# GpSimd's combine subtractions moved ahead of the experts' first powers, the moments of two batches taken together, and useless products in the last turn

### Which function is being tuned?

```python
h = _L0_tok_ref(x, ...)                       # patches @ W + b, class token, positions
h = h + _L0_attn_ref(_layernorm(h), ...)
h = h + _L0_ffn_ref(_layernorm(h), ...)

# _L0_ffn_ref
logits = einsum('bmd,npd->bmnp', x, phi_n)
D = softmax(logits, axis=1)                   # over tokens: dispatch
C = softmax(logits.reshape(b, m, n * p))      # over slots: combine
Xs = einsum('bmd,bmnp->bnpd', x, D)
hdn = layernorm(Xs) * ln_g + ln_b
hdn = gelu(einsum('bnpd,ndh->bnph', hdn, w1) + b1)
Ys = einsum('bnph,nhd->bnpd', hdn, w2) + b2
Y = einsum('bsd,bms->bmd', Ys, C)
```

### What does the change do?

GpSimd's subtractions for image 6 (`pool_combine(pool, LAST - 1)`) move from behind the third power of the experts to ahead of the first. VectorE takes the statistics and moments of the first two batches (experts 0 to 3 and 4 to 7) before the first norms, norms experts 2 and 3 before it scales pair 0, and takes the third batch (8 to 15) before the loop over the pairs instead of inside its first pass. TensorE does 2, 3 and 5 products of the identity with itself, whose results nobody reads, ahead of three parts of the last turn.

```diff
+        FILLED = {"m.turn2": 2, "a.s2": 3, "m.l0": 5}
...
+                if i == LAST and s in FILLED:
+                    if s == "m.turn2":
+                        pe.wait_ge(v_copied, B)
+                    keep_busy(pe, 4, FILLED[s])
...
-                for n in BATCHES[0]:
-                    dve_expert.stats(dve, n)
-                dve_expert.moments(dve, 0)
-                for n in BATCHES[1][0:2]:
-                    dve_expert.stats(dve, n)
+                for g in range(2):
+                    for n in BATCHES[g]:
+                        dve_expert.stats(dve, n)
+                    dve_expert.moments(dve, g)
                 for n in range(0, 2):
                     dve_expert.norm(dve, n)
                 dve_moe.dispatch(dve, LAST, 2)
+                for n in range(2, 4):
+                    dve_expert.norm(dve, n)
                 dve_expert.turned(dve, 0)
                 dve_moe.dispatch(dve, LAST, 3)
-                for n in range(2, 4):
-                    dve_expert.norm(dve, n)
                 dve_expert.turned(dve, 1)
-                for n in BATCHES[1][2:]:
-                    dve_expert.stats(dve, n)
-                dve_expert.moments(dve, 1)
                 for n in range(4, 8):
                     dve_expert.norm(dve, n)
+                for n in range(GE, STAT_LEAD):
+                    dve_expert.stats(dve, n)
+                dve_expert.moments(dve, 2)
                 dve_expert.ones_columns(dve)
...
-                    if p == 0:
-                        for n in range(GE, STAT_LEAD):
-                            dve_expert.stats(dve, n)
-                        dve_expert.moments(dve, 2)
...
-                pool_rstd_rows(pool, 0)
-                pool_rstd_rows(pool, 1)
-                pool_rstd_rows(pool, 2)
                 pool_combine(pool, LAST - 1)
-                pool_rstd_rows(pool, 3)
+                for g in range(4):
+                    pool_rstd_rows(pool, g)
                 pool_combine(pool, LAST)
```

### What does the profiler show before the change?

The page is one execution under the profiler, slowest core; times in us unless marked ns, Lnnn a source line. Parts: engine busy times, 40 slices in busy tenths (PEclk is TensorE's granted clock), DMA queues, the critical chain, the costliest instruction groups (busy, mean ns, idle before and its releaser), DMA issues.

```text
span 509.2 us, 9995 instructions; the slowest of 8 cores (502.1 to 509.2 us)
## 1 busy us (share of the span) xinstructions
PE 463.7 (91%) x3858; PEld 434.9 (85%) x3858; DVE 331.7 (65%) x880; ACT 233.0 (46%) x584; POOL 90.7 (18%) x110
## 2 busy tenths in 40 slices
PE   5956699999999999999988889699999999999997
PEld 5946579898999989999877888689999898899997
DVE  2574468887888878798785466957547657742421
ACT  1253236577775777757777345133333232334000
POOL 1320011320414204141041001341010110200000
PEclk8895869999999999999989999899999999999999
DMA  8510000070431404012059212399999999979211
GB/s 204 162 48 2 1 1 1 17 252 2 123 145 29 148 1 147 30 48 80 1 160 332 70 31 73 103 312 306 295 304 286 290 293 293 268 242 265 83 49 36
DMA packets 20039, 70.43 MB, mean 138 GB/s; under 512 B 2392, under 2 KB 12744, under 8 KB 15800
## 3 DMA queue, kind: packets, MB, share of 16 engines
q1 hardware_dynamic: 19032, 68.57, 44.4%
q10 hardware_dynamic: 960, 1.22, 1.0%
HBM read 51.08 MB, written 6.08 MB: 112 GB/s over the span
## 4 chain that ended last, share of the span: by engine, by line
PE 78%; DVE 10%; issue 5%; ACT 2%; DMA 2%; POOL 2%; DVEq 0%; POOLq 0%; ACTq 0%
PE ps L1273 11%; PE ps L1367 8%; PE ps L1241 8%; PE ps L724 8%; PE ps L392 7%; PE ps L785 7%; PE ps L1254 4%; PE ps L469 4%; PE ps L505 3%; PE ps L422 3%; PE ps L759 2%; PE ps L433 2%; PE ps L455 2%; PE ps L1223 2%; PE ps L490 2%
## 5 line engine op out<-in xcount | busy, mean ns | idle before, releaser
L1285 ACT ACTIVATE hid<-ps,b1T 128x128 f32<-128x128 f32 x192 | 53.0, 375 | 95.9 <-PE ps L1273 52.6
L1273 PE MATMUL ps<-wbuf,hid 128*128 128x192 f32 x384 | 66.3, 330 | 0.0
L1273 PEld LDWEIGHTS ps<-wbuf,hid 128*128 128x128 f32 x384 | 63.3, 193 | 0.2 <-ACT hid L1285 0.2
L546 ACT ACTIVATE S<-S,mn 99x99 f32<-99x99 f32 x192 | 61.8, 411 | 1.3 <-DVE mn L640 1.3
L1241 PE MATMUL ps<-xs,wbuf 128*128 128x128 f32 x384 | 50.1, 280 | 4.1 <-issue 4.0
L1241 PEld LDWEIGHTS ps<-xs,wbuf 128*128 128x128 f32 x384 | 45.8, 191 | 7.6 <-issue 5.7
L785 PE MATMUL ps<-xn,E 99*128 99x193 f32 x256 | 47.7, 329 | 1.9 <-ACT E L819 1.2
L724 PE MATMUL ps<-xn2T,phiT 96*128 96x198 f32 x256 | 46.7, 338 | 1.9 <-ACT xn2T L513 1.9
L1333 DVE COPY ys<-ps 128x384 f32<-128x384 f32 x32 | 17.9, 558 | 46.5 <-DMA ein<-ys 32.8
L1093 POOL TENSOR_TENSOR Td<-LT,tok_bc 128x396 f32<-128x396 f32 x32 | 33.2, 1065 | 76.2 <-ACT tok_bc L805 76.2
L724 PEld LDWEIGHTS ps<-xn2T,phiT 96*128 96x128 f32 x256 | 43.2, 192 | 2.9 <-ACT xn2T L513 2.3
(11 more groups left out here) (120 smaller groups left out, 791.9 us busy)
## 6 DMA issues: line engine op xcount, KB each, us to landing
wbuf<-in_w SPq DMA_DIRECT2D x32, 1152.0 KB, 10.8
ein<-xs SPq DMA_DIRECT2D x32, 192.0 KB, 2.8
wbuf<-in_xT SPq DMA_DIRECT2D x8, 594.0 KB, 6.2
combine_scratch<-Td SPq DMA_DIRECT2D x6, 792.0 KB, 4.6
CT_all<-combine_scratch SPq DMA_DIRECT2D x6, 792.0 KB, 8.0
ein<-ys SPq DMA_DIRECT2D x24, 193.0 KB, 8.6
cys<-ys SPq DMA_DIRECT2D x8, 193.0 KB, 8.0
out<-h_all SPq DMA_DIRECT2D x8, 148.5 KB
```

Source lines behind the costliest of these rows:

```text
L546: p = act.activation(s, s, ACT.Exp, bias=mn[:, t, n:n + 1], scale=-1.0)
L1273: mm = pe.matmul(ps[:, out_bank(p), u * EMB:(u + 1) * EMB], hid[p % 2][:, u, c, :], ew2[p % NW][:, u, c, :], start=(c == 0), stop=(c == HC ...
L1285: g = act.activation(hid[p % 2][:, u, m, :], ps[:, hidden_bank(p, u), m * 128:(m + 1) * 128], ACT.Gelu, bias=b1T[:, m, 2 * p + u:2 * p + u ...
```

### How fast was the old version?

| | before |
|---|---|
| time, median of 3 | 510.92 us (510.61 to 512.18) |
| time of the profiled execution | 510.98 us |
| its span, slowest core | 509.2 us (cores 502.1 to 509.2) |
| PE busy | 463.7 us (91%) |
| VectorE busy | 331.7 us (65%) |
| ScalarE busy | 233.0 us (46%) |
| GpSimd busy | 90.7 us (18%) |
| chain that ended last | PE 78%, DVE 10%, issue 5% |

### What happened to the run time?

The kernel now needs 1.4% less time.

The changed kernel took 506.59 us (median of 4 runs, 500.14 to 507.5) against 511.55 us (median of 4, 510.61 to 513.68): ratio of the means 0.986, 95% interval 0.982 to 0.991. It is faster, by 5.0 us by the medians and some 7 us by the ratio. Means and ratios leave out executions in which the cores of one die ran at a lower clock, such as one of the kernel before at 579 us. The profiled execution is the quickest of its four runs, 500.14 us, so its span flatters the change; durations inside a stage are what can be compared.

What follows compares the result with a forecast made beforehand. Chains through VectorE and GpSimd were taken to bound TensorE, and the weight stream from 336 us on. Terms: -3.25 - 1.1 + 0.75 - 1.2 = -4.8 us, -4.1 after give-back, so 506.8 us, range 503.8 to 510.2.

Steps and rivals of the forecast that it cites:

- The waits for the norms: Between the last turn and first experts, TensorE's waits of 1.95 and 1.30 us for norms of pairs 4 and 5 go: -3.25 us.
- that wait of 0.45 us: First experts: pair 1's norms no longer need their own wait, 0.45 us, kept as reserve outside the sum.
- The low clock near 320 us: First experts: granted clock 0.94 and 0.91, two outputs took 5.21 us instead of 4.07; saving about 1.1 us.
- The price of the early subtractions: Last turn's tail: first power starts 0.7 us late and the last shift may wait for a subtraction; +0.75 us in all.
- The useless products: Last turn: ten products fit three gaps and keep the clock high, -1.7 us, of which some 1.2 gets through.
- Part given back to the weight stream: From 336 us on, the weight stream keeps DMA full; part of the 4.8 us is given back, leaving -4.1.

### Why the forecast of 506.8 us was right, and which of its terms were mis-sized

**The main cause.** Most of the gain lies in the first four pairs of experts, and it comes from when and how fast VectorE normalizes the experts' rows. From the first expert product to the last spread of the token maxima the kernel before took 27.0 to 27.1 us on all eight cores and the changed one 21.3 to 21.4, which is 5.7 us. Both parts of the reordering count, and VectorE's new order, with the moments early, counts more:

| that stage, us | moments as before | moments early |
|---|---|---|
| subtractions behind the third power | 27.0 to 27.1 | 22.8 to 23.0 |
| subtractions ahead of the first power | 24.5 to 25.1 | 21.3 to 21.4 |

Alone, VectorE's new order gives 4.1 us and the moved subtractions 2.2; together they give 5.7, less than the sum, because once the power is early TensorE no longer waits for the norms themselves, whether four take 1.25 us or 3.78. The table's upper right cell has the ten useless products too, but alone they left the stage at 27.0 to 27.1, and without them the changed kernel still had 21.3 to 21.4. The new order on VectorE was tested as one piece: no run moved the third batch's moments without the second's.

**The waits for the norms: right in kind, too small.** The forecast read TensorE's two waits, 1.95 and 1.30 us, as the saving. Up to the outputs of pairs 1 and 2, counted from the first expert product, the saving is 4.9 us (18.1 against 13.2). Of this 0.9 is already there at the outputs of pair 0, because the rows of pairs 2 and 3 are normalized sooner; the forecast had read that wait of 0.45 us as pair 1's and kept it out of its sum as a reserve. The rest is 4.0 instead of 3.25: with the waits went 0.6 us of the turns themselves. On the slowest core they took 0.55 and 0.90 us apart, the second at half clock (0.42 to 0.47 us for a product instead of 0.27), and 0.82 in one go.

**The low clock near 320 us: right that it goes, priced wrongly.** The forecast took 1.1 us for it, from 24 output products in 5.21 instead of 4.07 us. They did shorten so, but TensorE's next work waits for VectorE, which has a reduction of 3 us and then a copy to do, and that wait grew from 0.9 to 1.2 us. In the kernel before the output products took 5.2 us on the two cores with 3.4 us of half clock and 6.4 to 6.5 on the six with 6.8, and yet VectorE's copy came 23.6 us after the first expert product on all eight. In the changed kernel it came at 17.9 us on all eight. So what the whole stage gains, 5.7 us, is what VectorE's chain gains, and the forecast's 3.25 and 1.1 us, 4.35 in all, fall 1.3 short of it. Low clock did cost something where it fell behind that copy: with only the subtractions moved, cores that had 2.3 to 3.4 us of it there were 0.3 to 0.6 us slower than the two without any. It went together with the waits for the norms: without the useless products the clock still stayed at 1.00 there.

**The price of the early subtractions: right in kind, too large.** The forecast was 0.75 us in the last turn's tail. The shift (VectorE's last subtraction of the slot maxima) took 0.96 us instead of 0.57 beside them, and putting them back shortened the stage from the last value products to the first expert product from 46.2 to 45.75 us: 0.45. As the Trainium skill puts it (SBUF — State Buffer, section Who interferes with whom), VectorE and GpSimd contend for a shared pair of ports, held for a whole instruction, when VectorE's operation is in a two-port mode, or has two SBUF inputs while GpSimd reads SBUF. The traces agree, though they do not show the mode: norms took 0.94 us each beside the subtractions and 0.31 without, the two-input shift 0.96 and 0.57, while a reduction of 396 elements beside them stayed at 0.57.

**The useless products: right in kind, a third of the size on most cores.** The forecast took 1.2 us, from a core that had 3.4 us of half clock in its last turn. Six of eight cores had about 10.2 us of it. With the products alone, the stage from the last value products to the first expert product fell from 49.7 us on six cores and 47.4 on the other two to 45.7 on three cores and 46.9 on five; the latter had a later 3.4 us of half clock, which costs 1.2. So 3.4 us of half clock in the last turn had cost 1.6 us and 10.2 us of it 4.0, and net of what came later the products are worth 0.5 to 4.0 us on a core. By themselves they gave 509.4 us as a whole (ratio 0.994, 0.991 to 0.997), and both reorderings without them 507.3 us (0.990, 0.987 to 0.993). The products cost nothing visible: the real work around them started as far apart as before. The Trainium skill (TensorE: Matmul & The Clock Gate, section Terms) prices low clock at the throttled time times the share of the clock that is lost; by that, as an estimate, 10.2 us would cost 5.1 and 3.4 us 1.7. The last turn lost 4.0 and 1.6, and the stage of the first experts, where TensorE waited for VectorE anyway, nothing for 3.4 or 6.8 us.

**Part given back to the weight stream: no such loss was found.** The forecast took off 0.7 us because DMA is full from 336 us on. The remaining pairs took 125.6 to 132.5 us per core before (mean 129.0) and 125.6 to 129.3 after (mean 127.4). In the four other kernels the mean was 129.0 to 130.8, and with both reorderings but no useless products 129.9, so one trace of each cannot tell a loss of a microsecond from scatter. The whole times speak against it: with both reorderings and no products the mean time fell from 512.3 to 506.9 us, by 5.3 us, and the stages give 5.7 less 0.45.

**What stays open.** The stages sum to 6.8 us on two cores of the kernel before and 9.2 on six, the profiled execution was 10.8 us quicker, and the medians differ by 5.0 and the ratio says 7. The slowest core before was one of the two that gain 6.8. The other three runs of the changed kernel took 506.5 to 507.5 us at a mean clock over the cores of 0.971 to 0.972 instead of 0.978; over 500 us that is some 3 us, estimated, and they left no trace. Their mean, 506.9 us, is no better than that of both reorderings without the products, so what the products add to the whole time of the changed kernel is not shown. The forecast came out right in part by luck: its sum, 4.8 us, was 2.0 to 4.4 us too small for the stages, and by the medians the time fell by less than the stages did; where in those runs the rest went is not shown.

### What carries over to other kernels?

Price a wait from the engine that holds the whole stage, here VectorE, and not from TensorE's idle times: here the copy that TensorE waited for moved by 5.7 us, while the two idle times read 3.25. Low clock ahead of a later wait counts for little. Look at all cores before pricing low clock, since the core with the longest span may have had the least of it where the change acts. Where an operation of one engine slows those of another, move it beside work that does not slow (here reductions instead of norms), but first make the value that the path waits for earlier; that gave nearly twice as much here.

### What did the runs show of the hardware?

- The low clock in the last turn came as about 3.4 us on some cores and 10.2 on others of the same execution, running the same program, and filling gaps of some 2.5 us in all kept the clock at 1.00 on every core there.
- How much it was goes with something 200 us earlier. In the three kernels without the useless products, the seven cores that had 13.7 us of half clock near 58 to 60 us had 3.4 in the last turn, and the seventeen with 3.4 or none near 60 us had 10.2. With the products in, six cores had those 13.7 us (five with the products alone, one with the full change), and of the cores with the products exactly these had another 3.4 us starting at 286 to 289 us. The cause of this link was not tested.
- A power of 8 elements per partition took GpSimd 1.64 us and one of 4 elements 1.01 us; VectorE stood idle for 2.03 us before the norms that waited for the third.
